# The fifth graph product of each sample moved from unit 21 to unit 19

### Which function is being tuned?

```python
def subset(Ai, c1w, c1b, c2w, c2b, c3w, c3b, rw, rb):      # three subsets
    inp = conv1x1(rw, rb, x)                                # 256 -> 256 channels
    m = tanh(x1[:, :, :, None] - x2[:, :, None, :])         # from the mean of x over time
    Af = einsum('or,nruv->nouv', c3w, m) + c3b[:, None, None]
    Af = Af * alpha[0] + Ai[None, None]                     # one 17x17 matrix per channel
    return einsum('ncuv,nctv->nctu', Af, inp)               # the graph product
y = relu(gbn_s * vmap(subset)(...).sum(0) + gbn_b + x)
# two branches: 1x1 conv, relu, 5-tap conv over time (dilation 1 and 2);
# a third: 1x1 conv, relu, max over 3 time steps; a fourth: 1x1 conv
out = relu(concatenate(branches) + x)
```

### What does the change do?

The fifth eighth (number 4, an even one) is issued by TensorE behind the channel convolution of unit 19 and no longer behind that of unit 21. Its copies on VectorE and ScalarE move from unit 21 to unit 20. The sixth eighth stays in unit 21, copied out in unit 22. In unit 20 of VectorE the copy of the fifth eighth now stands ahead of the addition `convolved`, in unit 21 it stood behind it.

```diff
-S2_AT = (10, 11, 13, 15, 21, 21, 25, 26)
-S2_OUT = (11, 12, 15, 16, 21, 22, 26, 26)
+S2_AT = (10, 11, 13, 15, 19, 21, 25, 26)
+S2_OUT = (11, 12, 15, 16, 20, 22, 26, 26)
```

### What does the profiler show before the change?

One profiled execution on the slowest core, in us unless ns is written; L12 is line 12 of the kernel. 1 busy time (PEld: TensorE's weight loads), 2 busy tenths in 40 slices (PEclk: granted clock), 3 DMA queues, 4 the chain that ended last, 5 costly groups with the idle time before them and its releaser, 6 DMA issues.

```text
span 3590.1 us, 108734 instructions
## 1 busy us (share of the span) xinstructions
PE 3503.9 (98%) x45792; PEld 3274.9 (91%) x45792; DVE 2801.2 (78%) x4783; ACT 2484.1 (69%) x4513; POOL 1314.1 (37%) x1012
## 2 busy tenths in 40 slices
PE   5999999999999999999999999999999999999996
PEld 5899999999999999999999999999999999999995
DVE  4677887788778887888778877888788878887787
ACT  3666776677767776777667766777677767776774
POOL 2343334333343334333433334333433343334330
PEclk9999999999999999999999999999999999999997
DMA  8888888888888898888888888889888888888973
GB/s 247 267 273 264 253 278 273 276 253 271 284 271 259 270 282 275 268 267 278 271 274 254 274 270 264 261 270 283 276 266 269 278 273 276 259 279 271 280 237 109
DMA packets 928529, 951.67 MB, mean 265 GB/s; under 512 B 20294, under 2 KB 657195, under 8 KB 928048
## 3 DMA queue, kind: packets, MB, share of 16 engines
q1 hardware_dynamic: 928048, 944.72, 84.7%
HBM read 511.71 MB, written 432.93 MB: 263 GB/s over the span
## 4 chain that ended last, share of the span: by engine, by line
PE 95%; DVE 1%; SPq 1%; DMA 1%; issue 1%; POOL 0%; ACT 0%; DVEq 0%; POOLq 0%; ACTq 0%
PE ps_inp L773 17%; PE ps_inp L774 16%; PE ps_inp L775 16%; PE ps_c L831 6%; PE ps_tr L831 6%; PE ps_tr L809 5%; PE ps_c L774 4%; PE ps_c L773 4%; PE ps_c L775 4%; PE ps_h L773 4%; PE ps_m L773 3%; PE ps_h L775 3%; PE ps_m L775 3%; PE ps_h L774 3%; PE ps_m L774 3%; PE ps_tr L796 1%
## 5 line engine op out<-in xcount | busy, mean ns | idle before, releaser
L773 PE MATMUL ps_inp<-x_high,rw_high 128*128 128x384 f32 (+1 forms) x3456 | 1169.8, 338 | 38.7 <-POOL x_low L398 33.9
L775 PE MATMUL ps_inp<-x_high,rw_low 128*128 128x384 f32 (+1 forms) x3456 | 1135.1, 328 | 0.0
L774 PE MATMUL ps_inp<-x_low,rw_high 128*128 128x384 f32 (+1 forms) x3456 | 1134.4, 328 | 0.0
L454 ACT ACTIVATE inp<-ps_inp,derived 128x384 f32<-128x384 f32 (+1 forms) x960 | 550.5, 574 | 607.7 <-PE ps_inp L775 603.5
L398 POOL TENSOR_TENSOR x_low<-x,x_high 128x768 fp32r<-128x768 f32 (+1 forms) x288 | 614.3, 2133 | 908.8 <-ACT x_high L445 908.8
L416 POOL TENSOR_TENSOR h_low<-h,h_high 128x272 fp32r<-128x272 f32 x384 | 254.4, 668 | 1341.4 <-DVE h_high L697 1341.4
L773 PEld LDWEIGHTS ps_inp<-x_high,rw_high 128*128 128x128 f32 x3456 | 651.6, 189 | 98.0 <-issue 79.6
L647 DVE TENSOR_SCALAR inp<-ps_inp,derived 128x384 f32<-128x384 f32 (+1 forms) x768 | 441.6, 575 | 305.6 <-PE ps_inp L775 280.6
L502 ACT ACTIVATE h<-ps_h,derived 64x136 f32<-64x136 f32 x1536 | 565.8, 368 | 147.8 <-PE ps_h L775 129.2
L774 PEld LDWEIGHTS ps_inp<-x_low,rw_high 128*128 128x128 f32 x3456 | 652.5, 189 | 3.2 <-issue 3.1
L775 PEld LDWEIGHTS ps_inp<-x_high,rw_low 128*128 128x128 f32 x3456 | 651.0, 188 | 0.1
(11 more groups left out here) (66 smaller groups left out, 5848.8 us busy)
## 6 DMA issues: line engine op xcount, KB each, us to landing
inpT<-inp_by_row SPq DMA_DIRECT2D x384, 1024.0 KB, 8.4
inp_by_row<-inp SPq DMA_DIRECT2D x480, 576.0 KB, 6.3
x<-in_x SPq DMA_DIRECT2D x96, 748.0 KB, 8.4
out<-x SPq DMA_DIRECT2D x96, 748.0 KB, 8.2
inp_by_row<-inp SPq DMA_DIRECT2D x96, 384.0 KB, 4.7
x<-in_x SPq DMA_DIRECT2D x48, 680.0 KB, 4.8
out<-x SPq DMA_DIRECT2D x48, 680.0 KB, 4.9
inp_by_row<-yT SPq DMA_DIRECT2D x6, 832.0 KB, 8.4
```

The lines of the kernel that those rows point to most:

```text
L454: nc.scalar.activation(staged(k, b), ps_s[q % 2][:, 0:vs * T].rearrange("c (v t) -> c v t", t=T), ACT.Identity, bias=der[:, D_IN + b:D_IN ...
L773: nc.tensor.matmul(out, w[0], a[0], start=first, stop=False)
L774: nc.tensor.matmul(out, w[0], a[1], start=False, stop=False)
L775: return nc.tensor.matmul(out, w[1], a[0], start=False, stop=last)
```

### What were the times without the change?

| | before |
|---|---|
| median of 3 runs | 3588.32 us (3587.22 to 3590.71) |
| the profiled execution, its own time | 3591.93 us |
| its span | 3590.1 us |
| mean granted TensorE clock | 0.992 |
| TensorE matmul busy (PE) | 3503.9 us, 98% |
| VectorE busy (DVE) | 2801.2 us, 78% |
| ScalarE busy (ACT) | 2484.1 us, 69% |
| GpSimd busy (POOL) | 1314.1 us, 37% |
| share of TensorE in the chain that ended last | 95% |
| DMA, mean rate | 265 GB/s |

### Did it help?

Change in run time: +0.37%.

The changed kernel takes 3601.35 us (median of 6 runs, 3595.39 to 3605.70) against 3587.98 us for the kernel before in the same rounds (6 runs, 3582.54 to 3590.71). The ratio is 1.0037, with a 95% interval of 1.0025 to 1.0049: slower by 13.4 us, between 9 and 18. The prediction was 3595 us, 0.2% slower.

The account below looks back on a forecast made before the run. The prediction took TensorE, busy for 98% of the span, to bound the kernel where the change acts. It summed 3588 + 9 for the switch - 2 counted back to about 3595 us, with a range of 3583 to 3606 us.

Parts of the forecast that it names:

- the switch on TensorE: Between channel convolutions and products: parted products each need a way in and out, 0.19 us more per sample, about 9 us.
- The fifth eighth's copy no longer competes with the sixth's ... nothing waits much for either: Copies of both products, and the eighth eighth's load starting some 3 us earlier: little waiting depends on either.
- the wait for VectorE's addition might grow: Ahead of the sixth eighth: VectorE copies the fifth before the addition, so the wait may grow in some samples; no size.
- something comes back: At TensorE's waits of the odd products, 6.8 us for VectorE's addition and 6.8 us of issue: 2 us counted back.
- The way to the other side: On TensorE: switch cost hides in slack, both waits vanish, about 3575 us; faster by over 0.2% had chance 0.19.
- both waits: TensorE's waits at the odd products: 6.8 us for VectorE's addition and 6.8 us of issue, only part from this pair.

Follow-up runs that it names:

- its control: The kernel before with ScalarE's relu of the second piece of the first output half one unit later: 3585.6 us against 3587.38 us, ratio 0.9994.

### Why was the prediction nearly right, and what it missed?

- **The main cause of the measured loss is the switch on TensorE.** The change parts two neighbouring graph products, and each then needs a way in from, and a way out to, the channel convolution. The medians over the samples show it: the 30 convolution matmuls of five units took 5.31 us in one block before and 3.22 + 2.34 us in two after (0.25 us more, of which 0.06 us is a short wait of the second product for VectorE), and the first product's slot went from 1.07 to 1.09 us. That makes 0.21 us per sample for the switch, the largest of three parts of the 0.43 us by which the stretch grew that reaches from the convolutions ahead of the fifth product to the end of the temporal convolution behind the sixth. The forecast was 0.19 us, 9 us in all, and only slightly low. With ScalarE's relu moved out of the way in both, the kernel with the parted products took 9.8 us (6 to 11) more than the one with the pair; 0.21 us of their 0.27 us per sample in this stretch is the switch and 0.06 us the wait for VectorE. The price works in both directions: where a second pair was joined, the switch less saved 0.20 us. With the products one unit apart, and no wait for VectorE or ScalarE in the way, the stretch was 0.22 us longer than with the pair. But the time of that kernel was only 2.6 us (0 to 6) over its control, and within the noise of the kernel before (ratio 1.0006, 0.9996 to 1.0015). So the switch is shown in the starts, and how much of it reaches the whole time is less certain.
- **The step that failed is "The fifth eighth's copy no longer competes with the sixth's ... nothing waits much for either", and with it a term that the sum puts at nothing.** The prediction looked at the copies as load and not at where ScalarE stands in its order. ScalarE's work there begins with the output of the channel convolution of unit 20. After the change the fifth product, 1.07 us, no longer stands between that convolution and the sixth product. ScalarE, which must finish one relu of 0.86 us and one of 0.91 us first, copies the sixth product's banks late against the sixth product, and the temporal convolution that reuses a bank waits: it begins 0.28 us after its neighbour instead of 0.18, and its first matmul lasts 0.40 us instead of 0.32. That is 0.16 us per sample. With the relu of 0.91 us put behind the copy, the loss was 8.0 us instead of 13.4 us, each against the kernel before in its own rounds (3595.35 and 3601.35 us), and the shortest sample was 72.48 us instead of 72.67 us. The same move in the kernel before did nothing clear of noise (ratio 0.9994, 0.9985 to 1.0004).
- **That the wait for VectorE's addition might grow was right and small.** It went from 6.8 to 7.5 us in the list of waits, and 0.06 us per sample shows in the gap before the sixth product. The sum gave it no size. With the copies left in their old units, so that VectorE's order was the old one, the loss was about the same (ratio 1.0038, 1.0025 to 1.0050), because the convolution behind then waited for ScalarE that much longer.
- **That something comes back was right, but its kind was not seen and 2 us was too little by these traces.** The irregular delay of a sample fell from 0.39 to 0.24 us in the one trace of each kernel, and small waits of 0.08 us per sample outside the stretch, which only the trace of before has, are gone. Part of the irregular delay is pauses in which TensorE waits for its own instructions; inside products they add up to 11.3 us before and 9.7 us after. In four traces all 70 pauses of over 0.5 us at products ended 1.19 to 1.59 us after a 16 KB instruction packet had landed. One such pause, of 1.09 us, stood in the very pair of products from which the prediction took its prices.
- **The sum.** Per sample, 0.21 us for the switch, 0.06 us for VectorE and 0.16 us for ScalarE make 0.43 us; 0.08 us of small waits elsewhere is gone, which leaves 0.35 us (0.36 us between the shortest samples), and 0.15 us less irregular delay leaves 0.21 us, 10 us for 48 samples. The medians of the runs say 13.4 us (9 to 18). The prediction had 9 us on and 2 us off. By these traces it was about 21 us on and 11 us off, so that 3595 us came close to the measured 3601.35 us is in part luck: a cost that was not seen and a gain that was counted too small took each other's place.
- **The way to the other side, that the switch hides in slack and both waits vanish,** needed slack on TensorE. There is none: the stretch grew by what the switch costs, and the two waits together only went from 13.6 to 12.0 us. (3588 less 13.6 us is 3574 us, not 3575.)
- Not settled: the kernel with the products one unit apart was only 2.6 us slower than its control, where 6 us would follow from its trace; and a kernel in which the third and the fourth product were joined and the fifth and the sixth apart had 26.8 us of such pauses ahead of or inside the products in `ps_c`, where before had 6.8 us, most of them in the sixth product, which stood alone, with the same instructions in another order.

### What carries over to other kernels?

On an engine that is busy all the time, count the changes of kind in its queue and price them from the starts in the timeline: here each product set apart costs 0.2 us, and no list of waits shows it. When a block is moved away from between two others, look at each engine that serves what comes behind: its old backlog is then in front of a nearer deadline, and a step with no deadline can go behind the one that has one. A new order of small instructions can also run into the instruction fetch: with the third and the fourth product joined, one kernel here was 23 us and one 43 us slower than before, and the second one's pauses stood mostly in a product that was alone. So try a new order on the chip before counting on the switches that it saves.

### What was unexpected in the hardware?

- TensorE can run out of instructions, by the timing of 70 pauses. Products of 64 loads and 64 matmuls were stopped in the middle, for 0.4 to 2 us as a rule. With two pairs per sample the pauses of over 0.1 us inside products added up to 22.6 us, against 11.3 us with one; with one pair at another place it was 38.7 us, of which some 26 us in a product outside the pair.
- Around a product of 52 rows and 17 columns between matmuls of 128 by 128, the first weight load did not run under the matmuls ahead of it. The load engine was idle for 0.25 us on the way in and for 0.20 us on the way out. Semaphore waits stand in the queue ahead of every product, also ahead of the second of a pair, which followed at 1.07 us, so they alone don't make it. Whether the shape or the kind of the operands does it was not tried.
- A short wait cost more than its own length. The temporal convolution began 0.10 us later against its neighbour, and its first matmul then took 0.08 us longer as well (0.40 us and not 0.32).
- The spread of the runs may have a part from the clock: the granted clock was 0.992 to 0.994 in the runs of the changed kernel, and the two runs at 0.992 were the two longest (3604.61 and 3605.70 us).
